# Mixture-of-experts kernel: the last tiles' power goes ahead of the sixth gather on GpSimd, the gate diagonals go to ScalarE, the residual of half the tokens goes to VectorE

### What is the reference?

```python
x = x + _L0_xattn_ref(_layernorm(x), ctx_1024, ...)
x = x + _L0_ffn_ref(_layernorm(x), ...)

# _L0_ffn_ref
probs = softmax(x @ Wg + bg)
top_v, top_i = top_k(probs, 2)
top_v = top_v / (top_v.sum(-1) + 1e-06)
for e in range(8):
    h = silu(x @ W1[e] + b1[e]) * (x @ W3[e] + b3[e])
    out = out + combine[..., e:e+1] * (h @ W2[e] + b2[e])
```

### What does the change do?

Three edits, in `before.py`'s words:

```diff
@@ GpSimd
             for j in range(1, AHEAD):
                 if j == 2:
                     rstd_step(TWICE + G - 1)
+                if j == FULL:
+                    last_powers()
                 gather(j)
-            last_powers()
...
-            def gate_diagonals():
-
-                pool.wait_ge(gate_ok, 1)
-                for t in range(TB):
-                    for k in range(K):
-                        ins = pool.tensor_scalar(diag[:, t, k, :], ident[:, :], gate_w[:, k, TB + t:TB + t + 1], None, ALU.mult)
-                ins.then_inc(diag_ok, 1)
...
                 if j == NT - AHEAD:
                     gather_gates()
-                    gate_diagonals()
@@ ScalarE
+            def gate_diagonal(t):
+
+                act.wait_ge(gate_ok, 1)
+                for k in range(K):
+                    act.activation(diag[:, t, k, :], ident[:, :], ACT.Copy, scale=gate_w[:, k, TB + t:TB + t + 1]).then_inc(diag_ok, 1)
...
                 gate_silu(j)
                 if j + 2 < NT:
                     expert_xT(j + 2)
+                if 0 <= j - (FULL + 5) < TB:
+                    gate_diagonal(j - (FULL + 5))
@@ VectorE, the end
+            dve.wait_ge(own_mm, 1)
+            dve.tensor_tensor(xn[:, 0:TB, :], x2[:, 0:TB, :], OWN_AT[0].rearrange("p (t d) -> p t d", d=P), ALU.add).then_inc(own_s, 1)
             dve.wait_ge(back[0][1], 16)
             for t in range(TB):
                 dve.wait_ge(first_w, t + 1)
-                dve.scalar_tensor_tensor(out=xn[:, t, :], in0=y_back[:, 1, t, :], scalar=gate_w[:, 1, t:t + 1], in1=y_back[:, 0, t, :],
-                                         op0=ALU.mult, op1=ALU.add).then_inc(second_s, 1)
+                dve.scalar_tensor_tensor(out=y_back[:, 1, t, :], in0=y_back[:, 1, t, :], scalar=gate_w[:, 1, t:t + 1],
+                                         in1=y_back[:, 0, t, :], op0=ALU.mult, op1=ALU.add).then_inc(second_s, 1)
+            dve.wait_ge(own_s, 1)
             dve.wait_ge(second_s, TB)
-            dve.wait_ge(own_mm, 1)
-            dve.tensor_tensor(xn[:, 0:TB, :], xn[:, 0:TB, :], OWN_AT[0].rearrange("p (t d) -> p t d", d=P), ALU.add).then_inc(o_ok, 1)
+            dve.tensor_tensor(xn[:, 0:TB, :], xn[:, 0:TB, :], y_back[:, 1, 0:TB, :], ALU.add).then_inc(o_ok, 1)
@@ TensorE, the end
-                    ins = pe.matmul(own_at(t), ..., y_sb[:, j % YR, :], start=False,
+                    ins = pe.matmul(own_at(t), ..., y_sb[:, j % YR, :], start=(n == 0 and t == 0),
...
-            for t in range(T):
-                pe.matmul(own_at(t), ident[:, :], x2[:, t, :], start=(t % TB == 0), stop=False, skip_group_check=True)
+            for t in range(TB, T):
+                pe.matmul(own_at(t), ident[:, :], x2[:, t, :], start=(t == TB), stop=False, skip_group_check=True)
...
-            pe.wait_ge(diag_ok, 1)
+            pe.wait_ge(diag_ok, TB * K)
```

More of the change, by code:

```diff
@@ L296, in build @@
         second_s = sem("second_s")
+        own_s = sem("own_s")
         o_ok = sem("o_ok")
@@ L1401, in own_rows @@
                 for t in range(T):
-                    ins = pe.matmul(own_at(t), back_to[:, n, t * P:(t + 1) * P], y_sb[:, j % YR, :], start=False,
+                    ins = pe.matmul(own_at(t), back_to[:, n, t * P:(t + 1) * P], y_sb[:, j % YR, :], start=(n == 0 and t == 0),
                                     stop=(n == DIRECT - 1 and t == TB - 1), skip_group_check=True)
```

### What does the profiler show before the change?

How to read it: one execution, slowest core, us unless ns; L and a number is a source line. 1 busy time by engine, 2 the same in 40 slices (tenths; PEclk the granted TensorE clock), 3 DMA queues, 4 the chain that set the end, 5 groups by cost and what they waited for, 6 DMA issues and landing times.

```text
span 161.9 us, 4080 instructions
## 1 busy us (share of the span) xinstructions
PE 146.7 (91%) x1217; PEld 137.4 (85%) x1217; DVE 103.0 (64%) x318; ACT 76.9 (47%) x214; POOL 85.6 (53%) x106
## 2 busy tenths in 40 slices
PE   6988896999999999897899898999997999999980
PEld 6977785779998999886778798999997999999970
DVE  0536699989899967987769764364633635665030
ACT  3078356857464694730633336335343445352031
POOL 3640002948553685304810897777777777987000
PEclk9999999999999999999999999999999999999999
DMA  4999895030000004038770298767337998401364
GB/s 145 315 311 290 218 163 92 6 107 26 2 2 4 0 0 130 18 108 265 238 216 12 65 313 300 249 186 256 117 115 231 344 324 278 133 20 49 116 159 130
DMA packets 23821, 24.50 MB, mean 151 GB/s; under 512 B 2525, under 2 KB 16713, under 8 KB 23801
## 3 DMA queue, kind: packets, MB, share of 16 engines
q1 hardware_dynamic: 20608, 20.57, 43.0%
q0 software_dynamic: 1440, 2.82, 5.9%
q10 hardware_dynamic: 1753, 0.87, 2.0%
HBM read 19.91 MB, written 4.33 MB: 150 GB/s over the span
## 4 chain that ended last, share of the span: by engine, by line
PE 54%; POOL 13%; DVE 10%; ACT 9%; issue 8%; DMA 3%; ACTq 1%; POOLq 0%; DVEq 0%
PE psum L1375 15%; PE psum L1436 8%; PE psum L1388 7%; POOL y_scratch L581 6%; PE psum L1418 5%; PE psum L1185 4%; POOL early L604 3%; DMA y_back<-y_scratch 3%; POOL g_room L572 2%; PE psum L1151 2%; PE psum L1153 2%; PE psum L1152 2%; DVE prob L848 2%; DVE negmax L843 2%; ACT g_room L650 2%
## 5 line engine op out<-in xcount | busy, mean ns | idle before, releaser
L1375 PE MATMUL psum<-probT,w 128*128 128x128 f32 x368 | 45.6, 277 | 2.8 <-issue 1.4
L1375 PEld LDWEIGHTS psum<-probT,w 128*128 128x128 f32 x368 | 43.0, 192 | 4.0 <-issue 2.1
L750 ACT ACTIVATE prob<-psum,bias_col 128x128 f32<-128x128 f32 x92 | 26.3, 368 | 37.8 <-PE psum L1375 37.8
L1095 DVE SCALAR_TENSOR_TENSOR probT<-psum,bias_col,prob 128x128 f32<-128x128 f32 x92 | 26.0, 344 | 28.1 <-ACT prob L750 27.4
L572 POOL DMA_INDIRECT g_room<-xf_scratch,idx x22 | 22.2, 1010 | 19.2 <-DVE idx L1029 7.6
L529 POOL TENSOR_TENSOR prob<-prob,rowsum 128x1232 f32<-128x1232 f32 x8 | 18.0, 2252 | 23.6 <-DVE rowsum L839 23.6
L1388 PE MATMUL psum<-w,probT 128*128 x184 | 25.1, 279 | 0.2
L1388 PEld LDWEIGHTS psum<-w,probT 128*128 128x128 f32 x184 | 22.6, 191 | 0.8 <-issue 0.6
L1436 PE MATMUL psum<-vo,probT 128*128 128x128 f32 (+1 forms) x160 | 19.3, 276 | 0.0
L1436 PEld LDWEIGHTS psum<-vo,probT 128*128 128x128 f32 (+1 forms) x160 | 18.5, 192 | 0.0
L581 POOL DMA_INDIRECT y_scratch<-xnT,out_row x16 | 15.8, 986 | 4.7 <-issue 4.1
(11 more groups left out here) (185 smaller groups left out, 209.8 us busy)
## 6 DMA issues: line engine op xcount, KB each, us to landing
w<-in_L_ffn_W_dram SPq DMA_DIRECT2D x54, 256.0 KB, 4.6
early<-in_L_xattn_W_kv_dram SPq DMA_DIRECT2D x2, 512.0 KB, 6.1
y_scratch<-zero_rows SPq DMA_DIRECT2D x2, 512.0 KB, 8.2
x_sb<-in_x_dram SPq DMA_DIRECT2D x2, 256.0 KB, 4.8
early<-in_L_xattn_W_q_dram SPq DMA_DIRECT2D x1, 512.0 KB, 5.9
early<-in_L_xattn_W_out_dram SPq DMA_DIRECT2D x1, 512.0 KB, 8.5
early<-in_L_ffn_b_dram SPq DMA_DIRECT2D x1, 512.0 KB, 5.1
xf_scratch<-xf SPq DMA_DIRECT2D x2, 256.0 KB, 2.6
```

Source lines behind the costliest of these rows:

```text
L750: act.activation(silu[:, j % 2, c, :], psum[:, 2 * (j % 2), c * P:(c + 1) * P], ACT.Silu, bias=bias_col[:, 0, bass.ds(expert, 1), c]).then ...
L1095: dve.scalar_tensor_tensor(out=hT[:, j % 2, c, :], in0=psum[:, 2 * (j % 2) + 1, c * P:(c + 1) * P], scalar=bias_col[:, 1, bass.ds(expert[j ...
L1375: ins = pe.matmul(psum[:, 2 * (j % 2) + a, c * P:(c + 1) * P], w13[:, j % WR, a, c * P:(c + 1) * P], xt[:, j % XR, :], start=True, stop=True)
```

### How fast was the old version?

| | |
|---|---|
| median of 3 runs | 162.56 us (162.53 to 163.21) |
| the profiled execution, its own time | 163.61 us |
| the span in its trace | 161.9 us |
| PE busy | 146.7 us, 91% |
| DVE busy | 103.0 us, 64% |
| ACT busy | 76.9 us, 47% |
| POOL busy | 85.6 us, 53% |
| granted TensorE clock, share of full speed | 0.999 |

### Faster or slower?

Run time went down by 1.3%.

The changed kernel takes 160.61 us (median of 4 runs, 159.87 to 161.55) against 162.55 us before; the ratio is 0.987, with a 95% interval of 0.984 to 0.990. In its second measurement (E4) it was 0.9874 (0.9846 to 0.9901). By the ratio it is faster by about 2.1 us (1.6 to 2.7), where 2.85 were forecast. The profiled execution took 159.87 us with a span of 157.9: it is the fastest of its four, while the profiled one of before (163.61 us) is slower than all other executions of before in that measurement.

A forecast was written before the change was run, and what follows sets the result against it. GpSimd's late queue was taken to bound the end. Scatter 20 comes 3.04 us earlier, TensorE's last diagonal products end 2.85 us earlier; taken from the 162.56 us median: 159.7 us, own range 159.2 to 160.3, 8 in 10 159.1 to 161.0.

The forecast's parts named there:

- rival 2: TensorE's wait at tile 7 has another cause than gather 8 and stays: 160.9 us, chance 0.10.
- The queue and the late gather: GpSimd's late queue sets scatter 20; gather 8, landing late, costs TensorE 1.12 us at tile 7.
- The two edits on GpSimd overlap: Moving power (3.19 us) and diagonals (5.04 us) brings scatter 20 only 3.04 us earlier; diagonals then add 0.
- Rival 1: The power, in its new place, blocks VectorE's chain to `idx`, at most 2.94 us: 162.7 us, chance 0.06.
- Rivals 3 and 4: ScalarE reloads its function table for diagonals, 166.7 us, chance 0.02; queue time given back elsewhere, 162.3 to 162.8, chance 0.03.
- The third edit's 1.0 us: Residual: TensorE loses four of eight identity products, VectorE adds instead; worth about 1.0 us here, alone none.
- TensorE keeps them: everything behind moves with it: TensorE gains 1.12 us at tile 7 from the earlier gather 8, and all later work starts that much sooner.

The follow-up runs named there:

- E4: The changed kernel measured again, against the kernel before: 160.54 us, ratio 0.9874.
- E1: The kernel before with only the move of `last_powers` on GpSimd: 160.28 us against 162.79, ratio 0.9862.
- E6: The kernel before with only gather 8 moved ahead of the last tiles' power: 162.64 us, ratio 0.9994.
- E2: The kernel before with only the diagonals moved from GpSimd to ScalarE: 161.28 us, ratio 0.9927.
- E5: The kernel before with only the residual edit (four identity products fewer on TensorE, an early addition on VectorE): 163.32 us against 162.86, ratio 1.0038.
- E8: The kernel before with SyncE's store of the gate weights one tile later: 163.53 us, ratio 1.0046.
- E3: The kernel before with the power's move and the residual edit, diagonals still on GpSimd: 160.66 us, ratio 0.9880.
- E7: The changed kernel with SyncE's store of the gate weights one tile later: 158.94 us against 162.86, ratio 0.9777.
- E10: The changed kernel with the gate weights stored one tile later and without the residual edit: 158.74 us, ratio 0.9751.
- E9: The changed kernel without its new semaphore `own_s`: 159.62 us against 163.13, ratio 0.9799.
- E12: The changed kernel with the gate weights stored one tile later and without the semaphore `own_s`: 158.35 us against 163.13, ratio 0.9726.

### Why was the prediction right, and where it was off?

**The number.** The measured 160.61 us lies outside the range of the forecast's own sum, 159.2 to 160.3, and inside the wider one of 8 in 10, 159.1 to 161.0. That one was widened for rival 2, which E1 refutes: that the number lies in it is luck. That the change is faster, and by which path through GpSimd and TensorE, was forecast rightly; the size was not.

**The queue and the late gather: right.** With the power moved, tile 7's stall vanished in every kernel that has the move or E6's, and stayed in E2, E5 and E8 (tile 7 at 4.09, 3.21 and 3.96 us after tile 6). E6 moves nothing but gather 8 and ends the stall, so the timeline's releaser, VectorE, was wrong, and the landing of gather 8 right.

**The two edits on GpSimd overlap: right.** E1 2.25 us, E2 1.2 us, and E3 like the changed kernel: the 5.04 us of diagonals add nothing to the 3.19 us of the power, since scatter 20 then waits for tile 20 in any case, which in E3 comes at the moment at which the queue does. E6 and E8 show the other half: while the queue is late, what TensorE gains is lost.

**Rival 1: not seen.** VectorE's chain from the cast of the floors to `idx` took 4.28 us in both traces, beside the power in the changed kernel and without it before. Its first and last row before:

```profile
84.19 0.16 DVE L1000 CAST floor<-floor_i 128x4 f32<-128x4 int32 x1
...
88.47 0.23 DVE L1029 TENSOR_SCALAR idx<-psum,row_base 128x18 uint32<-128x18 f32 x1
```

And in the changed kernel:

```profile
83.08 0.16 DVE L1001 CAST floor<-floor_i 128x4 f32<-128x4 int32 x1
...
83.47 0.23 DVE L1004 TENSOR_TENSOR low_pad<-lower,padded 128x64 f32<-128x64 f32 x1
...
87.36 0.23 DVE L1030 TENSOR_SCALAR idx<-psum,row_base 128x18 uint32<-128x18 f32 x1
```

Power and chain share 83.08 to 83.67 only, so this is a weak test of the rule: L1004, with two inputs in SBUF, began at 83.47 while the power still ran and took 0.23 us. The Trainium skill (SBUF — State Buffer, Who interferes with whom) would have it wait until 83.67; the trace doesn't show that, as L1039 didn't.

**Rivals 3 and 4: not seen.** No table load appeared, and a pair took 0.71 us (0.68 forecast). TensorE's stall at tile 14 came from SyncE's order (E7), and not from the gathers.

**The third edit's 1.0 us: the step that failed.** The prediction had it that without the edit the saving would be 1.9 and with it 2.85. On TensorE it is right: E3's copy out is 0.89 us ahead of E1's. But E1 is no slower. Of the 0.89, 0.53 go to the store: in E1 the first half's store is issued 1.39 us ahead of the second's and the last takes 2.70 us, in E3 0.40 us ahead and 3.23 us. Another 0.24 go to the semaphore, outside the span. What is left is 0.1. (0.14 of the 0.89 is E1's wider gap at tile 14; E10 and E7 have the same gap, and there the copy out gains 1.03, the store takes back 0.69 and the semaphore 0.24, which leaves 0.1 too.) The prediction took the time from the copy out to the end as fixed, whatever the other half's store did. The sum nevertheless nearly came out in the trace (2.97 us from tile 0 to the end against 2.85) because in the kernel before the two stores collide as well, 0.14 us apart.

**"TensorE keeps them: everything behind moves with it": too simple.** TensorE's gap at tile 14 was 3.86 us in the trace of before, but 4.10 to 5.27 in all the others that have it, at least 1.3 above a tile's step. Before, GpSimd's late queue hid it; in the changed kernel TensorE is the path to the end and it counts. Its removal gave 1.6 us from E4 to E7, which lie in two groups, and 1.2 us from E9 to E12 within one. So of the 0.75 us between 2.85 and the measured 2.1, 0.24 is the semaphore, a term that the sum didn't have, shown by E9. The other 0.5 stays open. The two profiled executions don't contain it (2.97 us from tile 0 to the end). A wider gap is one candidate: 0.24 wider in the profiled execution of the changed kernel, 0.6 to 0.7 in those of E3 and E1, unknown in the executions without a trace. The difference between chips is another: on the third chip E9 stands 3.3 us below before, and with the semaphore it would still be 3.0.

### What carries over to other kernels?

Take the time of a late queue from its last member that someone waits for, not from its sum: of two cuts of 3.2 and 5.0 us in one queue the first was worth 2.3 us alone, and the second nothing measurable beside it (E3 against the changed kernel), because the next limit lay 3 us behind. Once a queue no longer covers them, look through the other engine's stalls: a 1.3 us stall that was free before was worth 1.2 to 1.6 us afterwards, and took one changed number. Two parallel branches that each end in a store are cheapest when they don't end together; balancing them gave back 0.5 to 0.7 of the 0.9 to 1.0 us that it saved, and a new semaphore a quarter of a microsecond more.

### What did the runs show of the hardware?

A 256 KB store landed 2.3 us after its issue when the other one had gone out 1.1 us or more ahead of it, and 3.0 to 3.1 when the two went out within 0.24 us. One more semaphore in the program lengthened the time outside the span from 1.73 to 1.97 us; the Trainium skill (Runtime: NRT & Kernel Launch, The ~15µs preamble/postamble breakdown) says that the user semaphores are set to zero before and after the kernel, which could be a place for it, but no trace here shows that part. After TensorE had stood idle for 2.32 us (E6), its clock was granted at the lower level for some 3 us, and tile 14 cost 1.5 us more on top of the stall; after the 1.15 us in the changed kernel its passes took 2.02 us at a granted clock of 1.00. Executions differ by about 1 us before the first tile: TensorE's first products that use W_kv start at 7.45 us in the trace of before and at 6.51 in that of the changed kernel.
